# The factor that mixes two softmaxes moves from VectorE to GpSimd

### Which function is being tuned?

```python
attn1 = softmax(einsum('bhqd,bhkd->bhqk', q1, k1) / scale)
attn2 = softmax(einsum('bhqd,bhkd->bhqk', q2, k2) / scale)
lam = lambda_param.reshape(1, NUM_HEADS, 1, 1)
out = einsum('bhqk,bhkd->bhqd', attn1 - lam * attn2, v)
```

### What does the change do?

VectorE no longer computes `ratio`. GpSimd does so in two instructions: `share = s1 * -lam`, once the exponentials of the head are done, and `ratio = share * (1/s2)`, once VectorE's reciprocal is done. In each slot this comes ahead of GpSimd's other work. The mix waits for the same semaphore as before. `share` is a new buffer with the shape of `ratio`.

```diff
         def _(pool):
+            def ratio_of(q, h):
+
+                pool.wait_ge(exp_done, q * H + h + 1)
+                pool.tensor_scalar(share[:, h % 4], sums[:, h % 4, 0], t["neg_lam"][:, h:h + 1], None, ALU.mult).then_inc(share_ready, 1)
+                pool.wait_ge(share_ready, q * H + h + 1)
+                pool.wait_ge(inv_done, q * H + h + 1)
+                pool.tensor_tensor(ratio[:, h % 4], share[:, h % 4], inv[:, h % (2 * PER_BLK), 1], ALU.mult).then_inc(ratio_ready, 1)
+
             def step(b, par, now, before):
                 m = b - 1
                 for slot in range(H):
+                    if (at := lagging(b, par, slot, INV_LAG, now)) is not None:
+                        ratio_of(at[0], at[1])
...
             def drain():
+                ratio_of(B - 1, H - 1)
                 pool.wait_ge(inv_done, B * H)
...
                         dve.tensor_tensor(neg_bias[:, hp], row_max[:, hp], t["neg_score_scale"][:].unsqueeze(2).broadcast_to([P, 2, SB]),
                                           ALU.mult).then_inc(bias_ready, 1)
-                    if inverse is not None:
-                        q, h, _ = inverse
-                        dve.wait_ge(inv_done, q * H + h + 1)
-
-                        dve.scalar_tensor_tensor(out=ratio[:, h % 4], in0=sums[:, h % 4, 0], scalar=t["neg_lam"][:, h:h + 1],
-                                                 in1=inv[:, h % (2 * PER_BLK), 1], op0=ALU.mult, op1=ALU.mult).then_inc(ratio_ready, 1)
...
                 dve.reciprocal(inv[:, h % (2 * PER_BLK)], sums[:, h % 4]).then_inc(inv_done, 1)
-                dve.wait_ge(inv_done, last + H)
-                dve.scalar_tensor_tensor(out=ratio[:, h % 4], in0=sums[:, h % 4, 0], scalar=t["neg_lam"][:, h:h + 1],
-                                         in1=inv[:, h % (2 * PER_BLK), 1], op0=ALU.mult, op1=ALU.mult).then_inc(ratio_ready, 1)
                 mix(15)
```

More of the change, by code:

```diff
@@ L291, in attention @@
         ratio = sb("ratio", [P, 4, SB], F32)
+        share = sb("share", [P, 4, SB], F32)
         inv_spread = sb("inv_spread", [P, SB, P], F32)
@@ L317, in attention @@
         scores_done, max_done, bias_ready, exp_done = sem("scores_done"), sem("max_done"), sem("bias_ready"), sem("exp_done")
-        inv_done, ratio_ready, mix_done = sem("inv_done"), sem("ratio_ready"), sem("mix_done")
+        inv_done, share_ready, ratio_ready, mix_done = sem("inv_done"), sem("share_ready"), sem("ratio_ready"), sem("mix_done")
         inv_spread_ready, inv_rows_ready, o_whole_ready = sem("inv_spread_ready"), sem("inv_rows_ready"), sem("o_whole_ready")
```

### What does the profiler show before the change?

One profiled execution on the slowest core, in us unless ns is written; L12 is line 12 of the kernel. 1 busy time (PEld: TensorE's weight loads), 2 busy tenths in 40 slices (PEclk: granted clock), 3 DMA queues, 4 the chain that ended last, 5 costly groups with the idle time before them and its releaser, 6 DMA issues.

```text
span 1124.8 us, 20491 instructions
## 1 busy us (share of the span) xinstructions
PE 946.1 (84%) x7237; PEld 654.2 (58%) x7237; DVE 840.6 (75%) x1598; ACT 595.5 (53%) x1677; POOL 376.4 (33%) x552
## 2 busy tenths in 40 slices
PE   0274789898989898986757779999999999999985
PEld 0263566676767676763423356666666666666653
DVE  7654999999998989897769877757666665747443
ACT  0333877878787878797735655233223232232221
POOL 0000001010110101010137754666747584756421
PEclk9987999999999999998679999999999999999998
DMA  9146533434343434446118865545445443554000
GB/s 370 67 116 210 148 109 101 136 105 130 101 115 116 130 116 122 116 128 159 38 52 225 211 166 148 123 124 123 106 123 139 106 119 98 123 136 114 13 20 20
DMA packets 83062, 138.37 MB, mean 123 GB/s; under 512 B 9776, under 2 KB 58992, under 8 KB 77584
## 3 DMA queue, kind: packets, MB, share of 16 engines
q1 hardware_dynamic: 82960, 137.06, 44.6%
HBM read 103.38 MB, written 16.86 MB: 107 GB/s over the span
## 4 chain that ended last, share of the span: by engine, by line
PE 40%; DVE 4%; DMA 2%; issue 2%; ACT 1%; POOL 1%; DVEq 0%; POOLq 0%; ACTq 0%
PE ps_c L1109 16%; PE ps_h L1152 13%; PE ps_y L1165 7%; PE ps_r L1123 2%; DMA w_chunk<-in_wffn 2%; PE ps_f L1131 1%; DVE w_qkv L1322 1%; DVE gated L1317 1%; PE ps_f L1138 1%; DVE prod L1307 1%; POOL newton L102 0%; ACT sign L1198 0%; POOL rstd L103 0%; POOL prod_lo L1252 0%; DVE stats L1335 0%
## 5 line engine op out<-in xcount | busy, mean ns | idle before, releaser
L648 ACT ACTIVATE probs<-ps_s,neg_bias 128x256 f32<-128x256 f32 x512 | 236.0, 474 | 92.6 <-DVE neg_bias L809 91.7
L1109 PE MATMUL ps_c<-w_qkv,prod_hi 128*128 128x512 f16 (+3 forms) x1024 | 215.9, 300 | 28.4 <-DVE gated L1317 21.9
L1252 POOL TENSOR_TENSOR prod_lo<-prod,prod_hi 128x1024 f16<-128x1024 f32 x64 | 143.0, 2240 | 149.4 <-ACT prod_hi L1192 125.4
L801 DVE TENSOR_REDUCE row_max<-ps_s 128x4 f32<-128x1024 f32 x128 | 156.0, 1219 | 41.4 <-PE ps_s L462 40.9
L473 PE MATMUL ps_p<-x_halves,w_qkv 128*128 128x256 f16 x1344 | 160.0, 277 | 25.4 <-DVE qk L821 25.3
L1152 PE MATMUL ps_h<-y_hi,w_qkv 128*128 128x256 f16 x704 | 160.0, 274 | 1.4 <-DVE y_lo L1349 1.4
L1152 PE MATMUL ps_h<-y_lo,w_qkv 128*128 128x256 f16 x704 | 159.9, 274 | 0.0
L473 PEld LDWEIGHTS ps_p<-x_halves,w_qkv 128*128 128x128 f16 x1344 | 132.2, 99 | 46.0 <-DVE qk L821 28.6
L1109 PEld LDWEIGHTS ps_c<-w_qkv,prod_hi 128*128 128x128 f16 x1024 | 98.6, 98 | 92.2 <-issue 21.6
L1109 PE MATMUL ps_c<-w_qkv,prod_lo 128*128 128x512 f16 (+3 forms) x512 | 147.2, 300 | 0.0
L739 POOL TENSOR_TENSOR o_lo<-o_whole,o_hi 128x256 f16<-128x256 f32 x30 | 20.3, 678 | 361.0 <-ACT o_hi L673 361.0
(11 more groups left out here) (192 smaller groups left out, 1665.5 us busy)
## 6 DMA issues: line engine op xcount, KB each, us to landing
stack<-qk SPq DMA_DIRECT2D x384, 64.0 KB, 2.1
x_halves<-in_ctx_gate SPq DMA_DIRECT2D x16, 1024.0 KB, 10.1
xT<-in_ctx_gate SPq DMA_DIRECT2D x16, 1024.0 KB, 6.9
w_chunk<-in_wffn SPq DMA_DIRECT2D x8, 1056.0 KB, 7.8
w_chunk<-in_wffn SPq DMA_DIRECT2D x33, 256.0 KB, 5.3
toeplitz<-filt_halves_dram SPq DMA_DIRECT2D x8, 1024.0 KB
w_qkv<-toeplitz SPq DMA_DIRECT2D x32, 256.0 KB, 3.8
x_stage<-in_xT SPq DMA_DIRECT2D x4, 1024.0 KB, 8.8
```

Of the source, the lines that this page charges most:

```text
L648: ins = act.activation(probs[:, slot % 4, w, s, :], ps_s[:, 2 * (slot % 2) + w, s, :], ACT.Exp, bias=neg_bias[:, slot % 2, w, s:s + 1], sc ...
L801: dve.tensor_reduce(row_max[:, hp], ps_s[:, 2 * hp:2 * hp + 2], AX, ALU.max).then_inc(max_done, 1)
L1109: ins = pe.matmul(ps_c[:, n % 2, mb * P:D], x[:, h % 2, cols].rearrange("p g i j -> p (g i j)"), toep[:, h % TOEP_SLOTS, half, 0:D - mb * ...
L1252: pool.tensor_tensor(prod_lo[:, h % 2, at], prod[:, h % 2, at], prod_hi[:, h % 2, at], ALU.subtract).then_inc(lo_ready, 1)
```

### How long did it take before?

| what | value |
|---|---|
| median of 3 runs | 1125.68 us (1124.79 to 1128.11) |
| profiled execution | 1126.64 us, span 1124.8 us |
| share of the span | TensorE 84%, VectorE 75%, ScalarE 53%, GpSimd 33% |
| `ratio` on VectorE | 128 instructions, 100.9 us to 559.1 us |
| 240 to 300 us | TensorE 55.05, VectorE 54.22, ScalarE 49.28, GpSimd 7.13 us busy; clock 1.00 |

### What did the forecast say?

TensorE and VectorE were taken to set attention's pace in turns. About 6 us saved in VectorE-paced slots minus 1 us of lateness left 5 us: 1121 us predicted, range 1111 to 1129 us.

### Faster or slower?

Run time went down by 0.83%.

The kernel took 1117.3 us (1114.07 to 1119.32) against 1126.1 us before: a ratio of 0.9917, interval 0.9891 to 0.9943, so it is faster by 0.6 to 1.1%. Timed again beside the experiments it took 1117.6 us against 1125.7 us, a ratio of 0.9921 (0.9895 to 0.9948). The forecast was 1121 us, faster.

The account below looks back on a forecast made before the run.

Parts of the forecast that it names:

- The saving per head: VectorE in attention: one short instruction fewer per head frees 0.14 us, start to start, about 18 us over 128 heads.
- The share that survives: Attention slots paced by VectorE: only a third of the freed 18 us shortens the span, about 6 us.
- Lateness behind the root chain: Once per batch GpSimd's factor reaches VectorE's mix late: perhaps 0.1 us per batch, 1 us in all.
- Contention: GpSimd's factor lengthens VectorE's bias or mix by 0.2 us in most heads: about 1130 us; chance of slower 0.13.

### Why was the prediction right, and what it mis-sized?

**Main cause.** VectorE is rid of one instruction per head, and GpSimd takes it over in time that was idle: the kernel went from 1126.1 to 1117.3 us. With VectorE's instruction put back, its result unused, and GpSimd computing the factor all the same, it took 1122.5 us, so some 5 of the 8 us are lost again. With the instruction gone and GpSimd's copy (it spreads the reciprocals, once per four heads) kept ahead of the new multiplies, so that nothing pushed it back, it took 1114.0 us. Attention works off eight batches, each in 16 slots of one head, numbered from 0; the third to the seventh batch, called steady here, repeat to 0.03 us from trace to trace. A steady batch took 57.58 us before and 56.63 us with the instruction gone and the copy first, 0.95 us less; the multiplies ahead of the copy give 0.29 us of it back, which leaves 56.92 us for the change as it was made. This is shown for the five steady batches, 3.3 us together. The rest of the 8 us lies in the first and the last batch and in the start of the convolution, where the link to the instruction is shown only in part.

**The saving per head** was put at 0.14 us, the distance between two starts and not the 0.22 us that the instruction shows. Where the copy is not near, that was right: slot 8 of a steady batch went from 4.12 to 3.99 us, slot 12 from 3.78 to 3.65, slot 14 from 2.91 to 2.79. But in 22 of the 128 heads the copy ran beside the instruction, which then took about 0.41 us, and 0.33 us or more passed from its start to the next one. Against that the mixes, which the copy meets now, rose from 111.1 to 115.4 us. The prediction had neither, and the two nearly cancel: VectorE's busy time fell by 18.6 us, 0.145 us per head. That this is so near to the 18 us forecast is in part luck.

**The share that survives** was put at a third of 18 us, 6 us, because VectorE already stood 24.3 us before row maxima whose scores came late, and TensorE had little slack. Attention became 7.1 us shorter. In a steady batch six of the 16 slots (8, 9, 10, 12, 13, 14) lost 0.84 us together, slots 11 and 15 gave 0.25 us back, since VectorE then waited for ScalarE's cast and TensorE's scores, and the eight early slots, where the time set free went into VectorE's waits for the scores, lost 0.10 us; net 0.69 us of 16 x 0.14 = 2.24 in that batch, three tenths. With only the heads of slots 0 to 7 moved to GpSimd the steady batch stayed at 57.51 us, with only those of slots 8 to 15 it was 56.98 us, against 57.58 before and 56.92 with all moved. The prediction took all batches for alike. By the means of two traces the first batch gave 2.4 us and the last 1.4, but not all of that is the missing instruction: 1.5 us of the first batch goes with TensorE's granted clock in two of its slots, and the last batch was 53.21 and 53.64 us before, 53.29 and 50.82 after. Of the 2.5 us between the last two, 1.7 are one slot, 6.87 us at a granted clock of 0.75 and 5.19 us at full clock.

**What the prediction didn't have** is 2.6 us in the start of the convolution, which no instruction of the change touches (75.4 us in both traces before, 73.1 and 72.6 us after). Why it is shorter stays open. A higher clock is not the reason: the mean granted clock there was 1.00 in the first trace before and 0.93 in the first after. ScalarE waits there in order for pieces of the weights; at one point, in the first trace before, it waited 4.8 us and TensorE then stood 3.3 us, where TensorE stood 1.0 us after. But in the second trace before TensorE stood 1.3 us at that point, and the stretch was as long. The stretch took 74.3 us with nothing changed but a later copy, and 74.9 us with VectorE's instruction gone and the copy kept first, so it doesn't go with the instruction alone. This term, and the larger gain in the first and last batch, are why the forecast gain of 5 us came out at 8 to 9.

**Lateness behind the root chain**, the 14 instructions that hold GpSimd once per batch, was charged with 1 us in all. That was about right as a sum: VectorE waited for the factor 0.7 us in attention and 0.4 us at its end. GpSimd's two multiplies took 0.30 us each on the mean, not the 0.2 us put down for them.

**Contention** was named as the way to a slower kernel: GpSimd's multiplies would lengthen the bias or the mix by 0.2 us in most heads. Directly they don't: with the copy kept first, the mix beside GpSimd's multiply took its usual 0.87 us. But they push the copy back onto the mix (1.01 us instead of 0.87 for two), which is the 0.29 us per steady batch. The larger contention was in the kernel before, where the copy met the bias in slot 9 (0.40 us instead of 0.16) and in slots 1, 5 and 13 the very instruction that the change removes (0.41 us instead of 0.22). Delaying that copy alone, with VectorE's instruction in place, took a steady batch from 57.6 to 57.07 us, but the kernel only to 1123.8 us, 0.9983 of before (0.9965 to 1.0001): most of the steady batches' gain can be had in this way too, not that of the kernel. Where the copy ran beside the subtraction from PSUM (the memory of TensorE's products), as it did with the instruction put back and with the copy first, that subtraction took its usual 0.68 us.

The Trainium skill, GPSIMD Engine Reference, section Specifications, has GpSimd's SBUF interfaces shared with VectorE, with contention for VectorE instructions that have two SBUF inputs. The traces agree: the bias, the mix and the old factor, each with two inputs in SBUF, are lengthened (0.40, 1.01 and 0.41 us), the subtraction with one input in PSUM is not (0.68 us). The Trainium skill's Perfetto Trace Analysis, section Optimizing Scalar/DVE Operations, adds that offloading between those two engines might not help for that reason. Here the measurement decides the other way, by 8 us, for operands that are two columns wide; no run here moved wider ones.

### What carries over to other kernels?

A short instruction on an engine that paces some of the slots is worth the distance from its start to the next one, not its shown duration, and only in those slots. Read that distance in every kind of slot: here it was 0.14 us in most and 0.33 us or more in 22 of 128, where another engine held the instruction up. Count batch by batch, the first and the last by themselves. When small work goes to GpSimd, look which of its longer instructions is pushed back by it, and onto which VectorE instruction. Here the same change with the copy kept first had a shorter steady batch, 56.63 against 56.92 us. As a whole it took 1114.0 against 1117.3 us, in separate comparisons with the kernel before whose intervals overlap (ratios of 0.9872 to 0.9905 and of 0.9891 to 0.9943).

### What did the runs show of the hardware?

Between GpSimd's instructions and VectorE's with two inputs in SBUF, the one that started second paid. In the trace before, GpSimd's copy started 0.02 us ahead of a bias, and the bias took 0.40 us instead of 0.16. Twenty-six biases in that trace started while GpSimd's copy or its split of the output's low half was running, and each of them ended 0.01 to 0.02 us behind that instruction, whatever its own length became (0.37 to 0.67 us). In the trace after, 30 mixes started with 0.1 us or more of one of the two still to run, and ended 0.28 us behind it. When the mix was running first, GpSimd's own multiply took 0.37 us instead of 0.20, and the mix kept its 0.87 us. A tenth of a microsecond of order decided which engine paid.

In the first batch, around its slots 11 and 12, TensorE's granted clock is lower in both traces before and full in both after. The views give the window, its length, busy us by engine, clock, DMA share and GB/s. Before, first trace:

```profile
135.00:142.00 7.00, 5.06 (x38) 3.70 (x39) 5.17 (x12) 5.60 (x19) 0.00 (x0) 0.76 0.66 207
```

Before, second trace:

```profile
134.50:141.50 7.00, 5.14 (x39) 3.73 (x40) 4.99 (x11) 5.52 (x19) 0.00 (x0) 0.76 0.67 209
```

After, first trace:

```profile
134.00:140.00 6.00, 4.64 (x50) 3.59 (x48) 5.39 (x12) 5.90 (x21) 0.98 (x4) 1.00 0.59 200
```

After, second trace:

```profile
133.00:139.00 6.00, 4.13 (x45) 3.10 (x44) 5.39 (x12) 5.87 (x21) 1.20 (x4) 1.00 0.84 231
```

In the first trace before, TensorE had stood 2.11 us for the transposed copy at 136.9 us, then its next four transposes took 1.06 us instead of 0.60, at a granted clock of 0.50 from 137.7 to 141.0 us, the lower level, 1.2 GHz; in the first trace after it had stood 1.36 us, and they took 0.60 us. Slots 11 and 12 there are 8.45 and 8.48 us before, 6.97 us in both traces after: 1.5 us of the first batch's gain. The kernel with VectorE's instruction gone and GpSimd's copy kept first has 8.63 us there, so the clock's part doesn't hang on the instruction alone. Nor is the clock of the first batch higher as a whole after the change: its mean there was 0.87 and 0.81 in the traces before, 0.86 and 0.85 in those after.
